# GpSimd's addition of the finished rows waits for VectorE's last split of the attention result

**Trace summary.** How to read it: one execution, slowest core, us unless ns; L and a number is a source line. 1 busy time by engine, 2 the same in 40 slices (tenths; PEclk the granted TensorE clock), 3 DMA queues, 4 the chain that set the end, 5 groups by cost and what they waited for, 6 DMA issues and landing times.

```text
span 1184.3 us, 21609 instructions
## 1 busy us (share of the span) xinstructions
PE 1105.9 (93%) x7292; PEld 858.9 (73%) x7292; DVE 828.1 (70%) x1714; ACT 646.2 (55%) x1178; POOL 285.8 (24%) x304
## 2 busy tenths in 40 slices
PE   4787999998999899999999989999999999999997
PEld 2465777776777777776777767777677767777775
DVE  6896767775776767675777767777677757777753
ACT  4365555555655455664555566555466635556642
POOL 6492122211212212221221222122022212112211
PEclk8888999999999999999999999999999999999999
DMA  6941233331133333123333312333321233332210
GB/s 223 244 104 29 52 90 90 90 91 55 51 77 90 92 91 87 57 55 74 90 90 90 89 36 59 91 90 91 91 71 54 57 92 90 90 89 73 57 51 38
DMA packets 35568, 98.26 MB, mean 83 GB/s; under 512 B 9344, under 2 KB 10368, under 8 KB 35072
## 3 DMA queue, kind: packets, MB, share of 16 engines
q1 hardware_dynamic: 30992, 80.51, 25.5%
q10 hardware_dynamic: 4464, 16.25, 4.9%
HBM read 25.96 MB, written 16.78 MB: 36 GB/s over the span
## 4 chain that ended last, share of the span: by engine, by line
PE 76%; DVE 15%; issue 3%; ACT 3%; DMA 2%; POOL 1%; SPq 0%; POOLq 0%; ACTq 0%; DVEq 0%
PE gen L866 51%; PE values_sums L916 9%; PE scores L906 6%; DVE att_t L751 5%; PE gen L984 5%; PE scores L967 2%; PE values_sums L967 2%; DVE att L760 2%; DVE att_t L747 2%; DVE rden L764 2%; DVE att L768 1%; ACT rden L521 1%; ACT rden L516 1%; DMA xres<-in_x_dram 1%; DMA kstack<-att_t 1%
## 5 line engine op out<-in xcount | busy, mean ns | idle before, releaser
L529 ACT ACTIVATE squares<-gen 128x512 f32<-128x512 f32 x128 | 76.5, 599 | 342.6 <-PE gen L866 339.2
L866 PE MATMUL gen<-wo,att_t 128*128 128x512 f32 x768 | 192.6, 399 | 18.9 <-DVE att_t L751 18.9
L866 PEld LDWEIGHTS gen<-xt,wq 128*128 128x128 f32 x1536 | 185.4, 189 | 27.5 <-issue 27.5
L866 PE MATMUL gen<-xt,wq 128*128 128x256 f32 x1536 | 198.8, 285 | 0.0
L866 PE MATMUL gen<-wsin,xt 128*128 128x512 f32 x768 | 196.4, 399 | 0.0
L866 PE MATMUL gen<-wcos,xt 128*128 128x512 f32 x768 | 189.9, 396 | 2.5 <-DVE xt L738 1.7
L437 POOL TENSOR_TENSOR xres<-xres,squares 128x512 f32<-128x512 f32 x62 | 83.8, 1373 | 415.0 <-ACT squares L578 415.0
L866 PEld LDWEIGHTS gen<-wo,att_t 128*128 128x128 f32 x768 | 141.9, 188 | 56.9 <-DVE att_t L751 16.4
L866 PEld LDWEIGHTS gen<-wcos,xt 128*128 128x128 f32 x768 | 144.0, 188 | 38.2 <-DVE xt L738 2.0
L866 PEld LDWEIGHTS gen<-wsin,xt 128*128 128x128 f32 x768 | 140.1, 188 | 30.1
L511 ACT ACTIVATE probs<-scores 128x512 f32<-128x512 f32 x256 | 139.0, 599 | 35.4 <-PE scores L906 35.1
(11 more groups left out here) (107 smaller groups left out, 1478.1 us busy)
## 6 DMA issues: line engine op xcount, KB each, us to landing
qstack<-qt SPq DMA_DIRECT2D x384, 128.0 KB, 4.4
xres<-in_x_dram ACTq DMA_DIRECT2D x31, 512.0 KB, 4.7
out_dram<-xres SPq DMA_DIRECT2D x31, 512.0 KB, 2.8
kstack<-att_t SPq DMA_DIRECT2D x8, 256.0 KB, 8.2
probs<-in_L_xattn_w_q_dram SPq DMA_DIRECT2D x1, 1024.0 KB, 5.5
probs<-in_L_xattn_w_o_dram SPq DMA_DIRECT2D x1, 1024.0 KB, 5.2
kstack<-xt SPq DMA_DIRECT2D x4, 256.0 KB, 9.9
probs<-in_ctx_dram SPq DMA_DIRECT2D x1, 768.0 KB, 4.6
```

What stands on the lines that cost most here:

```text
L529: act.activation(sq_imag if u % 2 else sq_real[:, u // 2], gen[:, FFN_BANK[u], :], ACT.Square).then_inc(sq_done, 1)
L866: last = pe.matmul(out_, left(a, f), right(b, f), start=(f == 0 and n == 0), stop=(f == FT - 1 and n == 2))
```

**Old kernel.**

| | before |
|---|---|
| three timed runs | 1188.81, 1190.66, 1191.61 us |
| median | 1190.66 us |
| span of the profiled execution | 1184.3 us |
| TensorE matmul busy | 1105.9 us (93%) |
| VectorE busy | 828.1 us (70%) |
| ScalarE busy | 646.2 us (55%) |
| GpSimd busy | 285.8 us (24%) |
| chain that ended last, by engine | PE 76%, DVE 15%, issue 3%, ACT 3%, DMA 2%, POOL 1% |

**Reference program.**

```
def xattn(x, context):                   # x already normalised
    q = x @ w_q + b_q;  k = context @ w_k + b_k;  v = context @ w_v + b_v
    weights = softmax(q k^T / sqrt(32))  # per head
    return (weights v) @ w_o + b_o
def ffn(x):                              # x already normalised
    real = x @ cos(theta + theta_noise)
    imag = x @ sin(phi + phi_noise)
    return sqrt(real * real + imag * imag)
x = x + xattn(layernorm(x), ctx_768)
x = x + ffn(layernorm(x))
```

**Modification.** GpSimd's list gets one more wait. Before the two additions for tile `done` it now waits for `att_ready` of tile `s` as well, all four groups, which is signalled by the fourth `att_lo_part` of the step. Nothing is added to, or taken from, any other engine's list.

```diff
                 if done.exists and not is_step(done, NT - 1):
                     wait(pool, root_ready, done, SUB, SUB)
+                    wait(pool, att_ready, s, NG, NG)
                     for w in range(SUB):
                         pool.tensor_tensor(xres[:, done.batch, w], xres[:, done.batch, w], sq_real[:, w],
                                            ALU.add).then_inc(result_ready, 1)
```

**Effect.** Run time went down by 1.6%.

The change makes the kernel faster: 1170.73 us median (four runs, 1166.73 to 1174.88) against 1190.37 us for the kernel before (four runs, 1188.81 to 1191.61: the three listed above and one more of 1190.08). The ratio is 0.9837, with a 95% interval of 0.9809 to 0.9864, so about 19.6 us are gone. The profiled execution of the changed kernel took 1169.76 us, with a span of 1168.0 us.

The account below looks back on a forecast made before the run. The prediction took TensorE to bound the kernel and subtracted its whole wait for the fourth rest: 1190.66 - 18.9 = 1171.8 us. It forecast 1171.5 us, with a range of 1164 to 1182.

Parts of the forecast that it names:

- TensorE's wait as the bound: Before the output projection: TensorE idles 0.72 us until VectorE's fourth rest ends, 18.9 us in 30 steps, all of it going.
- The rest would fall to its median of 0.42 us: VectorE's fourth rest: held 1.13 us by GpSimd's addition, it would drop from 1.55 us and end near 566.40.
- Nothing else would begin to wait: After GpSimd's later pair: no new hold on VectorE's next work, 1.66 us for four; queries out at 568.77, before 570.09.
- The rival of the prediction: VectorE's work on queries or residual held 1.13 us, TensorE waiting: 15 us more, about 1206 us; chance of slower 0.04.
- GpSimd's pair would start some 0.5 us later and end near 0.5 us later: GpSimd's two additions: start at some 566.5, end near 569.2; only the store and next load of rows come later.
- a pair that runs wholly behind the rest: GpSimd's two additions: the change puts them behind VectorE's fourth rest, which should then end near 566.40.

**Why the prediction was right, and what it read too widely.**

The main cause: the fourth rest of the attention result, a VectorE subtraction with two operands in SBUF on which TensorE's output projection waits, started 0.02 us behind a GpSimd addition that also reads two operands in SBUF, and took 1.55 us instead of 0.42 us. TensorE waited for this rest for 18.9 us in 30 steps, of which 17.0 us in 29 steps stand beside such an addition. With the change the rest takes 0.42 us, that wait is gone, and the kernel went from 1190.37 to 1170.73 us. That the operands in SBUF make the hold is shown by a run in which GpSimd added at its old time but the rest read one operand from PSUM: 0.42 us for every fourth rest, and 1167.42 us for the kernel against 1190.17 us for the kernel before beside it. In one step of another run a GpSimd fill with zeros, which reads nothing, began 0.03 us ahead of the rest, and the rest took 0.42 us.

This agrees with what the Trainium skill states in the page "SBUF — State Buffer", section "SBUF: two separate sides": a VectorE instruction with two SBUF inputs and a GpSimd instruction that reads SBUF take an exclusive lock on a shared pair of ports, and whichever starts first has it for its whole instruction. The traces agree in both directions (GpSimd ahead by 0.02 us: the rest took 1.55 us; VectorE ahead by 0.06 us: the first addition took 1.51 us in place of 1.29), except that the instruction that came second lost 0.14 to 0.15 us less than what was left of the first one's record.

Point by point:

- TensorE's wait as the bound, and its size. The prediction took off TensorE's whole wait, 18.9 us, and reached 1171.8 us; it forecast 1171.5 us. The measured gain is 19.6 us between the medians. Not all of VectorE's saving was to be had: the rests became 33.0 us shorter in total, but the query products kept TensorE busy for the rest of that, so the waits, and not the busy time, were what to count. That the sum fell so close to the measured time is in part luck. One wait of 1.9 us among the 18.9 us was not the addition's: it ended at 82 us, ahead of the first addition at 147.2 us, and it is absent in a run where GpSimd's list was unchanged, only the store waited for the rest, and the time stayed at 1189.65 us. And the prediction left out that the output projection's matmuls, which took 192.6 us in total in both kernels with the long rests (before, and the one whose store alone waits), take 189.9 to 190.1 us in the four with short ones.
- The rest would fall to its median of 0.42 us. It did, to 0.42 us in the step shown, and the mean of all 128 instructions of the line fell from 688 to 431 ns.
- Nothing else would begin to wait. VectorE's split of the queries, four instructions with one operand in PSUM, took 1.66 us before and after, although GpSimd's pair now overlaps more of it (from 559.64 to 560.61 in the step shown). The rounded part of the queries, which the next score products read, was ready at 560.34, ahead of these products at 561.28. The rival of the prediction, a hold moved onto this work and a time of 1206 us, did not come about.
- GpSimd's pair would start some 0.5 us later and end near 0.5 us later. The start was right: 0.60 us behind the square root in place of 0.08. The end was mis-sized: it moved from 2.79 to 3.15 us behind the square root, 0.36 us, because the pair itself became shorter (2.55 us in place of 2.71), no longer held up by the rest. Apart from the store of the rows, one instruction of ScalarE waited for an addition, 2.7 us before and 2.8 us after.
- What the prediction read too widely: it counted on a pair that runs wholly behind the rest. The pair only has to start behind the start of the rest. With GpSimd waiting for the rounded part instead, so that its addition began 0.06 us after the rest and overlapped it, the kernel took 1166.48 us against 1190.17 us (ratio 0.9812, 95% interval 0.9785 to 0.9839), as good as the change within the intervals.

The later store of the finished rows is not the cause: in the run with the operand in PSUM the store went out 2.85 us after the square root, no later than the 3.02 us before, and in a run where a short fill with zeros replaced the addition the next load was issued 1.86 us earlier than before, and the kernel took 1166.63 us against 1190.17 us.

Two things stay open. The two profiled spans differ by 16.3 us (1184.3 and 1168.0), less than the medians; the spans of the four runs of the changed kernel lie between 1164.9 and 1173.1 us, so one pair of traces doesn't settle a difference of 3 us. In this pair TensorE's other waits add up to 57.6 us after and 53.3 us before. And that a GpSimd instruction that reads nothing does not hold up the rest was seen in a single step; in the others the fill did not begin ahead of the rest.

**What to carry to other kernels.**

When one line's instructions of one shape have a median of 418 ns and a maximum of 1560 ns, look at what GpSimd does at the start of the long ones; if both engines read two operands from SBUF there, and TensorE waits for the long one, the order of their starts is worth a wait. Let the instruction on the critical path start first, if only by some hundredths of a microsecond, or take one of its operands from PSUM where the value lies there too. Count as the gain what the waiting engine stood still (17.0 us here, beside the additions), not what the held instruction lost (some 33 us).

**What the runs showed of the hardware.**

What a collision costs follows one pattern here: the instruction that came second lost what was left of the other one's record, less 0.14 to 0.15 us. The rest came when 1.27 us of the first addition were left (567.25 - 565.98) and lost 1.13 us on its 0.42 us. The second addition, recorded from 567.20 on, came when 0.33 us of that rest were left (567.53 - 567.20) and lost 0.18 us, 1.47 us in place of 1.29. With VectorE first by 0.06 us, 0.37 us of the rest were left (0.43 - 0.06), and the addition lost 0.22 us. Why that part is not lost no run shows. So the bill is the length of the instruction that goes first: a short VectorE instruction ahead costs GpSimd 0.22 us, a long addition ahead costs VectorE 1.13 us. And between two additions of GpSimd that follow each other directly, VectorE got its turn: the rest ended 0.28 us after the first addition and 1.14 us ahead of the end of the second (568.67).
